# LayerNorm, attention and int8 FFN on one core: x of two batches transposed by DMA, one unit of the first gate/up tile by eight products

**Profiler page.** The page is one execution under the profiler, slowest core; times in us unless marked ns, Lnnn a source line. Parts: engine busy times, 40 slices in busy tenths (PEclk is TensorE's granted clock), DMA queues, the critical chain, the costliest instruction groups (busy, mean ns, idle before and its releaser), DMA issues.

```text
span 943.4 us, 13812 instructions
## 1 busy us (share of the span) xinstructions
PE 921.6 (98%) x4532; PEld 446.5 (47%) x4532; DVE 790.8 (84%) x1457; ACT 580.5 (62%) x852; POOL 178.4 (19%) x236
## 2 busy tenths in 40 slices
PE   7999999998999999999999999999999999999997
PEld 6566565653444444444444444444444343444443
DVE  7888596577988888888888888888888878998975
ACT  5553434646677766666666666677767555566651
POOL 0008999999000000000000000000000000000000
PEclk8999999998999999999999999999999999999999
DMA  7420200102011111111111111111123774444421
GB/s 269 164 90 1 90 0 22 46 1 90 14 66 64 65 68 67 67 67 67 67 67 67 67 67 67 67 67 67 67 87 114 321 292 157 157 156 156 156 100 45
DMA packets 18745, 87.79 MB, mean 93 GB/s; under 512 B 2320, under 2 KB 3600, under 8 KB 12688
## 3 DMA queue, kind: packets, MB, share of 16 engines
q1 hardware_dynamic: 18704, 87.24, 25.2%
HBM read 67.84 MB, written 18.35 MB: 91 GB/s over the span
## 4 chain that ended last, share of the span: by engine, by line
PE 86%; DVE 7%; DMA 3%; ACT 2%; issue 1%; SPq 0%; ACTq 0%; DVEq 0%
PE ps L789 52%; PE ps L980 12%; PE ps L941 4%; PE ps L619 2%; PE ps L623 2%; PE ps L621 2%; DMA tx<-x_feat 2%; PE ps L667 2%; PE ps L646 2%; PE ps L632 1%; PE ps L634 1%; PE ps L636 1%; PE ps L589 1%; PE ps L600 1%; PE ps L604 1%
## 5 line engine op out<-in xcount | busy, mean ns | idle before, releaser
L789 PE MATMUL ps<-xn,gu_s 128*128 128x512 f16 x672 | 158.8, 379 | 0.2 <-DVE work L1372 0.2
L789 PE MATMUL ps<-xn,gu_w 128*128 128x512 f16 x672 | 152.8, 380 | 4.7 <-DVE has_lo L1121 3.6
L789 PE MATMUL ps<-tx,gu_s 128*128 128x512 f16 x672 | 154.1, 383 | 0.1
L789 PEld LDWEIGHTS ps<-xn,gu_w 128*128 128x128 f16 x672 | 65.8, 98 | 85.1 <-DVE has_lo L1121 4.1
L789 PEld LDWEIGHTS ps<-tx,gu_s 128*128 128x128 f16 x672 | 66.2, 99 | 81.1 <-issue 2.9
L789 PEld LDWEIGHTS ps<-xn,gu_s 128*128 128x128 f16 x672 | 65.7, 98 | 79.5 <-DVE work L1372 0.7
L1360 DVE SCALAR_TENSOR_TENSOR work<-work 128x512 f16<-128x512 f32 (+1 forms) x120 | 84.7, 706 | 4.2
L789 PE MATMUL ps<-tx,gu_w 128*128 128x512 f16 x336 | 79.4, 379 | 0.7 <-DVE work L1378 0.7
L439 POOL PARTITION_ALL_REDUCE has_lo<-lo_sum x28 | 10.5, 374 | 353.7 <-ACT gu_w L1693 253.6
L1353 DVE TENSOR_SCALAR work<-work 128x512 f32<-128x512 f32 (+1 forms) x120 | 51.8, 432 | 26.7 <-ACT work L1763 26.6
L1763 ACT ACTIVATE work<-work 128x512 f32<-128x512 f32 (+1 forms) x88 | 55.0, 625 | 31.0 <-DVE work L1384 21.2
(11 more groups left out here) (225 smaller groups left out, 1763.9 us busy)
## 6 DMA issues: line engine op xcount, KB each, us to landing
gu_in<-w_gu SPq DMA_DIRECT2D x21, 1024.0 KB, 4.8
spare<-w_down SPq DMA_DIRECT2D x7, 1408.0 KB, 7.0
spill<-act_q SPq DMA_DIRECT2D x19, 512.0 KB, 2.6
xn<-spill SPq DMA_DIRECT2D x4, 2048.0 KB, 11.7
tx<-x_feat SPq DMA_DIRECT2D x8, 1024.0 KB, 5.7
gu_in<-x_tok SPq DMA_DIRECT2D x8, 512.0 KB, 3.8
gu_w<-x_tok SPq DMA_DIRECT2D x8, 512.0 KB, 6.3
out<-tx SPq DMA_DIRECT2D x16, 256.0 KB, 2.8
```

Source lines behind the costliest of these rows:

```text
L789: mm = nc.tensor.matmul(ps[:, bank, :], w[k], x[k][part], start=(start and k == 0 and part == 0), stop=(k == HK - 1 and part == 1), skip_g ...
```

**Old kernel.**

| | before |
|---|---|
| time, median of 3 runs | 946.53 us (945.38 to 946.79) |
| profiled execution, its own time | 945.15 us |
| span of the profile, first to last instruction | 943.4 us |
| TensorE busy (matmul) | 921.6 us, 98% |
| VectorE busy | 790.8 us, 84% |
| ScalarE busy | 580.5 us, 62% |
| GpSimd busy | 178.4 us, 19% |
| mean granted TensorE clock | 0.991 |

**Reference program.**

```python
xn = layernorm(x)                                  # over 1024 features
# attention, d = 256
qkv = xn @ Wqkv + bqkv
attn = softmax(q @ k.T / sqrt(d)) @ v
a = attn @ Wo + bo
# feed-forward, weights ternary times one scale
gate = (xn / 128) @ w_gate.T ; up = (xn / 128) @ w_up.T      # 2752 columns each
inter = silu(gate) * up
inter_q = trunc(clip(inter * 128, -128, 127))                # int8
down = inter_q @ w_down.T
f = trunc(clip(down * 128, -128, 127))                       # int8
out = x + a + f
```

**Change tried.**

- Batches 2 and 3: x is normalised by ScalarE (`split_high`), split there and on VectorE (`split_low`) while still in token order in `x_parts`, and each part of each 128-token tile is transposed by one DMA, 8 per batch, straight into `xn`. TensorE's 64 transposes of x for these batches, and their PSUM reads, are gone. Batches 0 and 1 stay as they were.
- Batch 3's statistics stand between the row maxima of batch 1; the loops over batches are written out.
- Tile 1, unit p = 1, uses eight products on plain tokens, so it needs no token sums of batches 2 and 3. GpSimd makes all four `other_sum`s, VectorE none.
- The half tile's elementwise work is done on 128 partitions for two batches at a time; tile 2's low-part flag also comes by the TensorE and VectorE path; attention's last low part moves behind tile 2.

```diff
+        x_parts = [tx[:, 1, i, :, :, :].rearrange("p l k s -> p (l k s)").rearrange("p (t n) -> p t n", t=TT)
+                   for i in range(2)]
...
-            with sp.Fori(2, B) as b:
-
-                sp.wait_ge(xt_ready, b * TT)
-                load_x(b)
-
-            sp.wait_ge(xt_ready, B * TT)
+            def turn(b):
+
+                for t in range(TT):
+                    for part, made in enumerate((xhi_ok, xlo_ok)):
+                        sp.wait_ge(made, b * TT + t + 1)
+                        sp.dma_start(xn[:, b, part, :, t * P:(t + 1) * P], x_parts[part][:, t, :],
+                                     transpose=True).then_inc(turned, 16)
+
+            sp.wait_ge(xt_ready, 2 * TT)
+            load_x(2)
+            turn(2)
+            load_x(3)
+            turn(3)
...
-            pool.wait_ge(xhi_ok, 3 * TT)
-            pool.wait_ge(xlo_ok, 3 * TT)
+            pool.wait_ge(turned, 2 * TURNS)
             for k in range(HK):
                 second_sums(k)
-            pool.wait_ge(xhi_ok, B * TT)
-            pool.wait_ge(xlo_ok, B * TT)
             pool.wait_ge(t_step, MADE_FIRST)
             for k in range(HK):
                 more_token_sums(k)
-            pool.wait_ge(gu_ready, B)
-            for i, k in enumerate(range(T3_DVE, HK)):
-                other_sum(i, k)
-            low_parts(2, 0)
-            for n in range(3, IT + HT):
+
+            pool.wait_ge(x3_used, 1)
+            for k in range(2):
+                other_sum(k)
+            reduce_max(EARLY_FLAGS + QKV, 1 - EARLY_FLAGS % 2)
+            for k in range(2, HK):
+                other_sum(k)
+            low_parts(EARLY_FLAGS, EARLY_FLAGS % 2)
+            for n in range(EARLY_FLAGS + 1, IT + HT):
...
+            def queries_keys(b, which=range(2 * DT)):
+
+                if b == 1:
+                    pe.wait_ge(xhi_ok, b * TT + TT)
+                    pe.wait_ge(xlo_ok, b * TT + TT)
+                else:
+                    pe.wait_ge(turned, (b - 1) * TURNS)
+                for f in which:
...
+            def summed(n, p):
+                return not (isinstance(n, int) and n == 1 and p == 1)
...
             def batch(b, flags=False):
 
 
-                transposes(b + 1, [0])
-
-                pe.wait_ge(v_ok, b * TT + TT)
-                transposes(b + 1, [1])
-
-                pe.wait_ge(qk_lo_ok, b * 4 + 4)
-                scores(b, range(0, 2))
-                transposes(b + 1, range(2, TT))
-
-                pe.wait_ge(v_lo_ok, b + 1)
-                scores(b, range(2, TT))
-                queries_keys(b + 1)
+                if b == 0:
+                    transposes(1, [0])
+
+                    pe.wait_ge(v_ok, TT)
+                    transposes(1, [1])
+
+                    pe.wait_ge(qk_lo_ok, 4)
+                    scores(0, range(0, 2))
+                    transposes(1, range(2, TT))
+
+                    pe.wait_ge(v_lo_ok, 1)
+                    scores(0, range(2, TT))
+                    queries_keys(1)
+                else:
+                    pe.wait_ge(qk_lo_ok, b * 4 + 4)
+                    scores(b, range(0, 2))
+                    queries_keys(b + 1, [0])
+
+                    pe.wait_ge(attn_lo_ok, b * DT)
+                    scores(b, range(2, TT))
+                    pe.wait_ge(v_ok, b * TT + TT)
+                    queries_keys(b + 1, range(1, 2 * DT))
...
-                    pe.wait_ge(inter_ok, c - 1)
+                    pe.wait_ge(silu_ok, c - 1)
...
-                            if isinstance(flag, int) and flag == 1:
-                                pe.wait_ge(early_lo_ok, 2)
+                            if isinstance(flag, int) and flag < EARLY_FLAGS:
+                                pe.wait_ge(early_lo_ok, flag + 1)
                             else:
-                                pe.wait_ge(has_lo_ok, flag - 1)
+                                pe.wait_ge(has_lo_ok, flag - (EARLY_FLAGS - 1))
...
+                if isinstance(n, int) and n == 2 and p == 0:
+                    low_rows(2, 0, sum_bank(0, 1))
...
             def gate_1_first(n, p, par):
 
                 pe.wait_ge(gate0_ok, unit_count(n, p, 1))
-                if SUMS[p]:
+                if summed(n, p):
                     multiply(sum_bank(par, p), weight_sum(par, 1), token_sum(p, 1))
                 else:
-                    multiply(sum_bank(par, p), weights(par, 0, 1), tokens(2 * p + 1, 1), start=True)
+                    c = 2 * p + 1
+
+                    def low():
+                        with pe.If_ne(tile_low[par], 0):
+                            add_low(sum_bank(par, p), par, (weights(par, 0, 0, True), tokens(c, 0)),
+                                    (weights(par, 0, 1, True), tokens(c, 1)))
+
+                    multiply(sum_bank(par, p), weights(par, 0, 0), tokens(c, 0), start=True,
+                             between=low).then_inc(x3_used, 1)
...
+                    mm = multiply(b, weights(par, 0, 1), tokens(c, 1), start=True)
...
-
+            def statistics(b):
...
+            def token_scales(b):
+
                 dve.wait_ge(std_ok, b + 1)
                 nc.vector.reciprocal(rstd[:, :], std[:, :]).then_inc(rstd_ok, 1)
                 dve.wait_ge(rstd_ok, b + 1)
                 nc.vector.tensor_scalar(rstd_x[:, :], rstd[:, :], X_UNIT, None, ALU.mult).then_inc(rstd_x_ok, 1)
                 dve.wait_ge(rstd_x_ok, b + 1)
-                if first:
+                if b == 0:
                     nc.vector.scalar_tensor_tensor(neg_mean[:, :], mean_var[:, 2:TT, 0], -1.0, rstd_x[:, 2:TT],
                                                    ALU.mult, ALU.mult).then_inc(neg_mean_ok, 1)
+                elif b >= 2:
+                    nc.vector.scalar_tensor_tensor(std[:, :], mean_var[:, :, 0], -1.0, rstd_x[:, :],
+                                                   ALU.mult, ALU.mult).then_inc(neg_mean_ok, 1)
+
+            def normalise(b, first=False):
+
+                statistics(b)
+                token_scales(b)
...
+            def split_low(b, tiles):
+                for t in tiles:
+                    dve.wait_ge(xhi_ok, b * TT + t + 1)
+                    nc.vector.tensor_tensor(x_parts[1][:, t, :], x_at[t], x_parts[0][:, t, :],
+                                            ALU.subtract).then_inc(xlo_ok, 1)
...
+                if b == 0:
+                    x_low(1, range(0, 2))
+                    row_maxima(0, range(0, 2))
+                    x_low(1, range(2, TT))
+                    row_maxima(0, range(2, TT))
+                elif more:
+                    row_maxima(b, range(0, 2))
+                    statistics(b + 2)
+                    row_maxima(b, range(2, TT))
+                else:
+                    row_maxima(b, range(TT))
                 exponent_biases(b)
-                if isinstance(b, int) and b == 0:
+                if b == 0:
                     early_tile_max(1)
-                if not more:
+                elif more:
+                    token_scales(b + 2)
+                else:
                     gu_scales(0, 0)
                 soft_normalise(b)
+                if b == 0:
+                    statistics(b + 2)
+                    token_scales(b + 2)
                 if more:
-                    normalise(b + 2)
+                    split_low(b + 2, range(0, TT - 1))
                 else:
                     half_errors()
                 qk_low(b + 1)
                 prob_t_low(b)
+                if more:
+                    split_low(b + 2, range(TT - 1, TT))
                 if not more:
                     low_flags(0, 0, 0)
...
+            def half_inter(i):
+                dve.wait_ge(silu_ok, 2 * i + 2)
+                nc.vector.tensor_tensor(sig0[:, i, :], sig0[:, i, :], mag[:, i, :], ALU.mult).then_inc(inter_ok, 2)
+
+            def half_quantise(i):
+
+                done = 2 * i + 2
+                dve.wait_ge(mag_ok, done)
+                nc.vector.tensor_scalar(rnd, mag[:, i, :], HALVES_UP, HALVES, ALU.add, ALU.max).then_inc(rnd_ok, 2)
+                dve.wait_ge(rnd_ok, done)
+                nc.vector.tensor_scalar(tmp, rnd, HALVES_DOWN, ONES, ALU.subtract, ALU.add).then_inc(floor_ok, 2)
+                dve.wait_ge(floor_ok, done)
+                dve.wait_ge(sgn_ok, done)
+                nc.vector.scalar_tensor_tensor(sgn[:, i, :], tmp, ONES_DOWN, sgn[:, i, :],
+                                               ALU.subtract, ALU.mult).then_inc(signed_ok, 2)
+                dve.wait_ge(signed_ok, done)
+                for e in range(2):
+                    c = 2 * i + e
+                    nc.vector.tensor_scalar(act_q[ROWS[e], HALF_SLOT, c * CH:(c + 1) * CH], sgn[ROWS[e], i, :],
+                                            127.0, -128.0, ALU.min, ALU.max).then_inc(q_ok, 1)
+
+            half_inter(0)
+            prob_t_low(B - 1)
+            half_quantise(0)
+            low_flags(1, 1, 1)
+            half_inter(1)
+            gate_0(1, 0, 1)
```

(200 more changed lines are left out.)

49 lines of the change are left out of this document (13 added, 36 removed).

**Outcome.** Run time went up by 0.99%.

The changed kernel takes 955.8 us (median of 4 runs, 953.69 to 956.86) against 946.15 us before (945.38 to 946.79), a ratio of 1.0099 with a 95% interval of 1.008 to 1.0119. It is 1% slower, where 1.2% faster was forecast. The profiled execution took 956.86 us, its span is 955.1 us.

What follows compares the result with a forecast made beforehand. TensorE, busy 98% of the span, was taken to bound the kernel. Terms -8.2 + 1.8 - 6 = -12.4 us, with about 1.5 us taken back for short waits, gave 935.5 us; range 930 to 949 us.

Steps and rivals of the forecast that it cites:

- The prediction's step on GpSimd: GpSimd's sums: they end later but are needed a whole tile later; no time put down for them.
- The 8.2 us for 64 transposes off TensorE: TensorE, batches 1 to 3: 64 of 96 x transposes leave its stream, a gain of 8.2 us.
- 1.5 us: Taken back for new short waits: third and fourth batches' scaling, splitting and DMA transposes, and the last tile's late pair.
- The 6 us for the flag ahead of tile 1: Ahead of tile 1: VectorE's flag comes earlier, recovering nearly all of 4.2 us idle and about 2 us slow clock.
- The 1.8 us for the eighth product: TensorE: one added product, 8 matmuls of 512 columns, costs 1.8 us.
- the strongest way to a slower kernel: Eight DMA transposes, 7 us each in sequence, outlast a batch; TensorE waits 12 us in two batches: about 962 us.

**Why the prediction was wrong.**

**The main cause.** The changed kernel is slower because TensorE stops for 14.8 us ahead of tile 3, for a flag that GpSimd reduces too late, and then loses about 2.9 us more at a reduced clock. The flag's input was ready at 273.1 us; the reduction started at 287.28 us. By the change, GpSimd had in between the last two differences of batch 3 (13.6 us), placed between two cross-partition reductions, and it loses 6.85 us on going from reduction to elementwise work and 7.65 us on going back. With all four differences ahead of both reductions, no work removed but tile 3's scale taken from tile 2's maximum, TensorE no longer waited for the flag and the kernel took 944.6 us in place of 955.8. With the two differences left out and only a one-column addition in their place it took 939.8 us. So the flag would have been in time with either the work or the two turns alone; with both it was not.

**The prediction's step on GpSimd failed.** It said that GpSimd's sums end later but are needed a whole tile later, and put nothing down for them. It followed only the sums. The same instruction stream also carries the maximum and the flag of tile 3, and the change put these between and behind the differences. The row that would have warned was in the trace of before: GpSimd's first token sum there starts 7.00 us after a reduction, released by "issue":

```profile
67.26 0.36 POOL L435 PARTITION_ALL_REDUCE early_gmax<-early_wmax  x1 [12.71 <-DVE early_wmax L1115]
74.63 1.14 POOL L458 TENSOR_TENSOR gu_w<-xn 128x512 f32<-128x512 f16 x1 [7.00 <-issue]
```

The Trainium skill has such a cost too, in GPSIMD Engine Reference, section 2.1 Instruction dispatch: a first call to a freshly loaded kernel pays some 6 us, with no instruction to be seen. The gaps here, 5.85 to 7.70 us with no instruction in them, are near that; that they are code loads is not shown by these runs.

**The 8.2 us for 64 transposes off TensorE: less than half of it came.** Where tile 1 begins the changed kernel was 3.3 us ahead, where the forecast had 8.2 less 1.5 us. Of the 64 transposes, 16 stood ahead of batch 1's first scores; these came at 103.7 us in both kernels. The next stretch, which held 32, took 43.3 us in place of 47.9. The one after, from batch 2's first scores to batch 3's, which held the last 16, took 47.6 us in place of 46.0. There TensorE reached the values of batch 3 before ScalarE had copied the queries and keys, which stood behind the half tile's low parts; it waited 2.3 us and its clock fell to 0.67. With the copies of the first two blocks moved ahead the wait was gone and the stretch took 43.5 us; in a profile with the old order and as late a start of batch 2 it took 44.7 us. Why the first 16 brought nothing is open.

**The 6 us for the flag ahead of tile 1: right, at 7.0 us.** TensorE's 3.6 us wait for VectorE's flag is gone with its clock dip, and tile 1's first unit took 8.6 us in place of 15.6, 7.0 us less. At its end the changed kernel was 10.3 us ahead, where the forecast had 8.2 - 1.5 + 6 = 12.7 us.

**The 1.8 us for the eighth product: right in size,** and a wait of 1.7 us for VectorE came with it; with both, the lead was 6.9 us where tile 3 begins.

**The DMA transposes, named as the strongest way to a slower kernel, were harmless.** Each lands 3.3 us after its issue (median of 16), the eight of batch 2 go out within 17.8 us and those of batch 3 within 18.7 us, and TensorE waited for none of them. The forecast had 7 us each as the danger.

```profile
L333 SPq DMA_TRANSPOSE xn<-tx x16: 1232/1333/2115, 82.2 to 139.9; - x16
...
DMA to landing us min/median/max: 3.1/3.3/5.0
...
82.19 17.80 SPq L333 DMA_TRANSPOSE xn<-tx  x8
```

**What the flag hid.** With GpSimd's order mended the kernel took 944.6 us and did not reach the 937 to 940 us that were expected with the flag's stop out of the way. The four differences cost something wherever they stood: with all on GpSimd in one piece, VectorE's work in tile 2 was slow beside it and TensorE waited 4.2 us; with two on VectorE (944.0 us), 5.7 us. Only with two left out was there no such wait. So the change as designed, with the order mended, is worth 0 to 0.3% and not 1.2% (ratios 0.9981 [0.9968, 0.9994] and 0.9987 [0.9972, 1.0002]).

**What to carry to other kernels.**

When work moves to an engine that is mostly idle, list everything else in that engine's stream and ask when each consumer needs it; 19% busy says nothing of one late item. On GpSimd, group cross-partition reductions and elementwise work, and count some 7 us for each change of kind, as measured here, visible as idle released by "issue" in an old trace. Shortening TensorE's stream shows the order of the other engines' work: look, for each wait that the change shortens, at what ScalarE and VectorE do ahead of the item that TensorE will need next.

**What the runs showed of the hardware.**

- GpSimd idles 5.85 to 7.70 us between a PARTITION_ALL_REDUCE and a TENSOR_TENSOR with nothing to wait for, both ways, even for an addition of 128x1. Between two reductions there is no such time: before the change one starts 1.83 us after the end of another, released by VectorE.
- VectorE and GpSimd hold each other up in SBUF. A subtraction of 128x1024 on VectorE with two SBUF operands took 1.22 us with GpSimd idle and 2.34 us beside its sums; one of 128x512 took 0.69 and 1.67 us, while those that read one operand from PSUM kept their time (0.68 us each beside GpSimd). One of GpSimd's additions of 128x512 took 1.14 us and, the next time, beside such a subtraction, 2.14 us. Moving the split of x from PSUM to SBUF thus made it dearer: it took 1.2 us before the change, also beside GpSimd. The Trainium skill says as much in GPSIMD Engine Reference, section 1 Specifications: GpSimd's SBUF interfaces are shared with VectorE, and they contend when VectorE's instruction has two SBUF inputs or is in a two-port performance mode. For two inputs the trace agrees. Instructions of VectorE with one input were slowed as well, 1.26 us beside GpSimd in place of 0.43; in which mode they ran no run here shows.
- That contention can be lopsided. In the profiled executions of two variants, whose program up to there is that of the changed kernel, one such subtraction took 8.7 us, while GpSimd's sums kept 1.14 us each; TensorE then waited 4.7 us at batch 0's attention, and batch 2 began 7 us later. Those executions took 949.84 and 959.81 us where their medians were 944.58 and 953.08. What decides between the two is open.
- A DMA transpose of 256 KB between places in SBUF lands in 3.3 us.
